# A graph network on one core: six blocks of the last count product summed in six PSUM banks, among the steps that make the last normalised rows

### Which function is being tuned?

```python
# third layer: mean over the cliques of a node, then a linear map
x = x + L2(h)          # out = (sum of x_clique[dst] over src) / count @ W.T + b
h = jnp.maximum(_layernorm(x, axis=-1), 0.0)
# fourth layer: a sum over edges into each node, then a gated unit
agg = jax.ops.segment_sum(m[src], dst, num_segments=n_nodes)    # m = (h @ W_in.T + b_in) @ W_msg
gi = agg @ W_ih.T + b_ih
gh = h @ W_hh.T + b_hh
...
x = x + (h_new @ W_out.T + b_out)
```

### What does the change do?

In the order that is taken for sorted edges, blocks 0 to 5 of the last count product are no longer made behind the loop. Six PSUM banks (0, 1, 4, 5, 6, 7) each hold the running sum of one of them; after the rows of step i are split into planes, TensorE multiplies source group i of all six blocks (84 matmuls), and lin3 runs up to two steps ahead. SyncE loads the six pieces of a step between its stores and loads of rows: two after the store of x, four after the store of the rows. Three of the six pieces lie in slots of the odd blocks, three in the unused part of agg; there is one copy of each. lin3 now waits until its bank pair has been read (lin3_read) in place of the new x. Behind the loop come block 6, with the last source group of the six among it, block 7, and then the blocks from 8 on as before. Blocks from 6 on use banks 2 and 3. VectorE copies the six sums out before it signals area_free3. Several semaphores are merged. The core of the diff:

```diff
+        def six_piece(b):
+            if b < IN_ODD:
+                return piece[:, 1, b]
+            return agg[:, SIX * TD + (b - IN_ODD) * W:SIX * TD + (b - IN_ODD + 1) * W].bitcast(F16).rearrange(
...
+                    if rows_stored:
+                        rows_stored()
+
+                def written():
                     sp.wait_ge(sem("rows_out"), NS * 16 + 16)
                     sp.wait_ge(sem("x_out"), NS * 16 + 16)
-                    sp.sem_inc(sem("rows_written2"), 16)
-
...
                 sp.wait_ge(sem("agg_done"), 3)
 
-            def finish_loading():
...
-                    load_piece(0, 0, k)
-                for k in range(FREE_ODD):
-                    load_piece(1, 1, k)
-
-                def between():
-                    load_piece(0, 0, SUBS - 1)
-                    for k in range(FREE_ODD, SUBS):
-                        load_piece(1, 1, k)
-
-                finish(between)
-
-            branch(sp, order, both(both(finish, edges_any(3)), summed_any), both(finish_loading, load_pieces(3)))
+            def load_six(i, blocks, first=False):
+                for b in blocks:
+                    if not first:
+                        sp.wait_ge(sem("six_used"), (i - 1) * SIX + b + 1)
+                        sp.sem_inc(sem("passed"), 1)
+                    sp.dma_start(six_piece(b).rearrange("p q n d -> p (q n d)"),
+                                 cells_dram[b, bass.ds(i, 1), :, :].rearrange("o p n -> p (o n)")).then_inc(
+                        sem(f"piece1_{b}"), 16)
+
+            def stage_loading():
+                load_x(0)
+                sp.wait_ge(sem("sums_made"), 2)
+                load_six(0, range(SIX), True)
+                step(0, True)
+                with sp.Fori(1, NS - 1) as i:
+                    step(i, True, lambda: load_six(i, range(2)), lambda: load_six(i, range(2, SIX)))
+
+                def last_rows():
+                    load_six(NS - 1, range(2))
+                    for k in range(SUBS):
+                        load_piece(SIX, 0, k)
+
+                step(NS - 1, False, last_rows, lambda: load_six(NS - 1, range(2, SIX)))
+                for k in range(SUBS):
+                    if k < SIX:
+                        sp.wait_ge(sem("six_used"), (NS - 1) * SIX + k + 1)
+                    load_piece(SIX + 1, 1, k)
+                written()
+
+            load_x, step, stage_any, written = stage(2, x_dram)
+            branch(sp, order, both(both(stage_any, edges_any(3)), summed_any), both(stage_loading, load_pieces(3)))
 
             sp.dma_start(hs[:], rows_of(rows_dram, 0)).then_inc(sem("h_in4"), 16)
...
-                        pe.wait_ge(sem("planes_ready3"), k + 1)
...
-                    for k in range(FREE_ODD):
-                        ready(1, k)
-                        products(1, k)
-                    ready(0, SUBS - 1)
-                    products(0, SUBS - 1).then_inc(sem("piece_used"), 1)
-                    for k in range(FREE_ODD, SUBS):
-                        ready(1, k)
-                        products(1, k).then_inc(sem("piece_used"), FREE_ODD + 1 if k == FREE_ODD else 1)
 
                 def multiply_block(b, par, i, cliques, first=False, width=NSUB, parts=2):
...
                         multiply_block(0, 0, 0, True, first=True)
                     else:
-                        multiply_pair()
-                        multiply_block(2, 0, 1, False)
-                    with pe.Fori(int(not cliques), L2B // 2 - cliques) as i:
+                        finish_six()
+                        multiply_block(SIX + 1, 1, SIX // 2, False)
+                        multiply_block(SIX + 2, 0, SIX // 2 + 1, False)
+                    with pe.Fori(0 if cliques else SIX // 2 + 1, L2B // 2 - cliques) as i:
                         multiply_block(i * 2 + 1, 1, i, cliques)
...
                 pe.wait_ge(sem("agg_staged"), i + NS + 1)
-
-                pe.wait_ge(sem("x_new"), i + 1)
+                pe.sem_inc(sem("passed"), 1)
+
+                pe.wait_ge(sem("lin3_read"), i + 1)
                 product(pB, [(agg_s, wt["WcT"][:])]).then_inc(sem("lin3"), 1)
+
+            def lin3_any():
+                with pe.Fori(0, NS) as i:
+                    lin3(i)
+
+            def six_products(i, first=False, last=False):
+                pe.wait_ge(sem("planes_ready3"), i + 1)
+                pe.sem_inc(sem("passed"), 1)
+                for b in range(SIX):
+                    pe.wait_ge(sem(f"piece1_{b}"), i * 16 + ODD_LOADS + 16)
+                    for j in range(SHS):
+                        for p in range(2):
+                            done = mm(p_six[b][:], planes[:, p, bass.ds(i * SHS + j, 1), :].rearrange("p o n -> p (o n)"),
+                                      six_piece(b)[:, :, j, :], start=(first and j == 0 and p == 0),
+                                      stop=(last and j == SHS - 1 and p == 1))
+                    done.then_inc(sem("six_used"), 1)
+
+            def lin3_among():
+                lin3(0)
+                lin3(1)
+                lin3(2)
+                pe.wait_ge(sem("fold_taken"), 3)
+                six_products(0, first=True)
+                with pe.Fori(1, NS - 2) as i:
+                    lin3(i + 2)
+                    six_products(i)
+                six_products(NS - 2)
 
             def rows_read():
                 pe.wait_ge(sem("x_new"), NS + 1)
 
-            branch(pe, order, both(rows_read, sum_any(3)), multiply(3))
+            branch(pe, order, both(both(lin3_any, rows_read), sum_any(3)), both(lin3_among, multiply(3)))
...
-                act.wait_ge(sem("x_new"), i + 1)
+                act.wait_ge(sem("lin3_read"), i + 1)
                 act.sem_inc(sem("passed"), 1)
                 for b in range(SB):
...
+            def take_six(rows_written):
+
+                def f():
+                    for b in range(SIX):
+                        dve.wait_ge(sem("six_used"), (NS - 1) * SIX + b + 1)
+                        V.tensor_scalar(agg[:, b * TD:(b + 1) * TD], p_six[b].rearrange("p q d -> p (q d)"), 1.0 / SCALE, None,
+                                        ALU.mult)
+                    rows_written()
+                return f
+
...
                 for b in range(SB):
-                    V.scalar_tensor_tensor(out=n3[:, b, :], in0=blocks(pB[:, 0:W])[:, b, :],
-                                           scalar=inv_cnt[:, bass.ds(i * SB + b, 1)], in1=blocks(r_s)[:, b, :],
-                                           op0=ALU.mult, op1=ALU.add)
+                    last = V.scalar_tensor_tensor(out=n3[:, b, :], in0=blocks(pB[:, 0:W])[:, b, :],
+                                                  scalar=inv_cnt[:, bass.ds(i * SB + b, 1)], in1=blocks(r_s)[:, b, :],
+                                                  op0=ALU.mult, op1=ALU.add)
+                last.then_inc(sem("lin3_read"), 1)
                 if not first:
```

More of the change, by code:

```diff
@@ L58 @@
 KD = 4
-FREE_ODD = 3
+SIX = 6
+IN_ODD = 3
 SPLIT_AT = 3
@@ L294, in build_gnn @@
         p_block = [ps[:, n * TILE:n * TILE + TD].rearrange("p (q d) -> p q d", d=SUBD) for n in range(2)]
+        p_even_odd = [ps[:, n * TILE:n * TILE + TD].rearrange("p (q d) -> p q d", d=SUBD) for n in (2, 3)]
+        p_six = [ps[:, n * TILE:n * TILE + TD].rearrange("p (q d) -> p q d", d=SUBD) for n in (0, 1, 4, 5, 6, 7)]
         p_flip = [ps[:, n * TILE:n * TILE + W] for n in (2, 4)]
@@ L336, in piece_count, with last_count @@
         def piece_count(l, par, i):
-            return i * 16 + layer_base(l) * 16 * (NBLK // 2 + 1 - par) + 16
+            return i * 16 + layer_base(l) * 16 * (NBLK // 2 + 1 - par - SIX // 2) + 16
+        ODD_LOADS = NBLK // 2 * 16
+        def last_count(par, k, i):
+            return piece_count(3, par, i) + (NS * 16 if par == 1 and k < SIX else 0)
         PIECE_CREDIT = 2 * SUBS
@@ L368, in stage, with load_x, step @@
                 x2 = row_slots[s]
-                sp.dma_start(slot(x2, 0), rows_of(source, 0)).then_inc(sem("x_in"), 16)
-                def step(i, more, between=None):
+                def load_x(i):
+                    sp.dma_start(slot(x2, i), rows_of(source, i)).then_inc(sem("x_in"), 16)
+                def step(i, more, x_stored=None, rows_stored=None):
                     sp.wait_ge(sem("x_seen"), i + 1)
@@ L379, in step, with stage_any @@
                     if more:
-                        sp.dma_start(slot(x2, i + 1), rows_of(source, i + 1)).then_inc(sem("x_in"), 16)
+                        load_x(i + 1)
                     sp.wait_ge(sem("x_new"), i + 2)
                     sp.dma_start(rows_of(x_dram, i), slot(x2, i)).then_inc(sem("x_out"), 16)
-                    if between:
-                        between()
+                    if x_stored:
+                        x_stored()
                     sp.wait_ge(sem("h_rows"), i + 1)
                     sp.dma_start(rows_of(rows_dram, i), slot(new_rows, i)).then_inc(sem("rows_out"), 16)
```

(120 more changed lines are left out.)

21 lines of the change are left out of this document (11 added, 10 removed).

### What did one profiled run look like?

The page is one execution under the profiler, slowest core; times in us unless marked ns, Lnnn a source line. Parts: engine busy times, 40 slices in busy tenths (PEclk is TensorE's granted clock), DMA queues, the critical chain, the costliest instruction groups (busy, mean ns, idle before and its releaser), DMA issues.

```text
span 2212.4 us, 62769 instructions
## 1 busy us (share of the span) xinstructions
PE 1962.4 (89%) x22393; PEld 1775.2 (80%) x22393; DVE 1515.3 (68%) x3127; ACT 1233.9 (56%) x3189; POOL 139.4 (6%) x120
## 2 busy tenths in 40 slices
PE   1139999999999999999998999999998628999997
PEld 1139999999999999999997777777887527888854
DVE  8388888888888888888885666667874571000066
ACT  5466666666666666666663888888985440000043
POOL 4700000000000000000000000000001250000011
PEclk7569999999999999999998999999999859999999
DMA  8312212212222122122224233333783158988722
GB/s 228 95 49 97 99 71 100 99 71 98 83 90 98 71 100 98 72 98 80 92 98 172 99 143 137 126 126 125 289 315 99 52 147 338 334 300 300 269 68 73
DMA packets 184480, 304.13 MB, mean 137 GB/s; under 512 B 12641, under 2 KB 135958, under 8 KB 184174
## 3 DMA queue, kind: packets, MB, share of 16 engines
q1 hardware_dynamic: 180506, 290.74, 37.5%
q0 software_dynamic: 3904, 12.50, 1.8%
HBM read 202.70 MB, written 100.48 MB: 137 GB/s over the span
## 4 chain that ended last, share of the span: by engine, by line
PE 79%; DVE 7%; ACT 5%; issue 4%; DMA 2%; DVEq 1%; SPq 1%; ACTq 0%; POOLq 0%; POOL 0%
PE ps L858 25%; PE ps L950 22%; PE ps L847 10%; PE ps L841 6%; PE ps L942 6%; PE ps L928 3%; PE ps L1119 2%; ACT edge_area L1255 1%; PE ps L1026 1%; DMA hs<-node_rows 1%; PE ps L1034 1%; ACT edge_area L1208 1%; DVE carry L1642 1%; DMA node_rows<-edge_area 1%; ACT edge_area L1417 1%
## 5 line engine op out<-in xcount | busy, mean ns | idle before, releaser
L1255 ACT CAST edge_area<-ps 128x392 f16<-128x392 f32 x784 | 405.3, 517 | 394.2 <-PE ps L841 394.2
L858 PE MATMUL ps<-big,rows_area 128*128 128x128 f32 x4802 | 576.9, 277 | 0.0
L858 PEld LDWEIGHTS ps<-big,rows_area 128*128 128x128 f32 x4802 | 552.1, 192 | 0.0
L847 PE MATMUL ps<-edge_area 128*128 128x98 f16 x6272 | 416.6, 208 | 0.0
L1261 ACT COPY big<-ps 128x392 f32<-128x392 f32 x784 | 414.6, 529 | 0.5 <-PE ps L847 0.3
L1738 DVE TENSOR_TENSOR edge_area<-lo_pair,carry 128x1024 f16<-128x1024 f16 x392 | 269.6, 688 | 129.7 <-PE ps L847 126.2
L847 PEld LDWEIGHTS ps<-edge_area 128*128 128x128 f16 x6272 | 331.1, 97 | 0.0
L841 PE MATMUL ps<-edge_area 128*128 128x98 f16 x3136 | 275.9, 209 | 19.1 <-DVE edge_area L1744 11.6
L950 PE MATMUL ps<-big,agg 128*128 128x256 f16 (+1 forms) x2450 | 279.7, 272 | 0.0
L950 PE MATMUL ps<-big,rows_area 128*128 128x256 f16 (+1 forms) x2450 | 264.4, 271 | 9.6 <-DMA big<-edge_counts 9.6
L950 PEld LDWEIGHTS ps<-big,rows_area 128*128 128x128 f16 x2450 | 236.4, 98 | 37.8 <-DMA big<-edge_counts 10.2
(11 more groups left out here) (248 smaller groups left out, 1815.9 us busy)
## 6 DMA issues: line engine op xcount, KB each, us to landing
big<-edge_counts SPq DMA_DIRECT2D x336, 448.0 KB, 5.0
edge_counts<-edge_area SPq DMA_DIRECT2D x49, 1568.0 KB, 5.6
hs<-node_rows POOLq DMA_DIRECT2D x14, 448.0 KB, 4.3
edge_area<-x_stream SPq DMA_DIRECT2D x14, 448.0 KB, 3.9
node_rows<-rows_area SPq DMA_DIRECT2D x1, 3136.0 KB, 12.5
agg_s<-node_rows SPq DMA_DIRECT2D x49, 64.0 KB, 4.9
agg_s<-in_x SPq DMA_DIRECT2D x49, 64.0 KB, 1.8
x_stream<-agg_s SPq DMA_DIRECT2D x49, 64.0 KB, 1.5
```

The source lines that it names most:

```text
L847: last = mm(pair_of(p_weight[s % 4], c), sources_of(slot, r, c), cells_of(oh, slot, r, c), start=(c == 0 and oh is oh_whi), stop=(c == 3 a ...
L858: last = mm(p_sum, h0[:, n, :], w32[:, par, n, :], start=(n == 0), stop=(n == NB - 1))
L1255: nc.scalar.copy(store_slot[:, par, :, cols], p_count[s % 2]).then_inc(sem("count_taken"), 1)
```

### What were the times without the change?

| What | us |
|---|---|
| Median of 3 runs | 2196.71 (2195.46 to 2198.11) |
| The profiled execution, its own time | 2214.04 |
| Its span in the profile | 2212.4 |
| TensorE (PE) busy | 1962.4 (89%) |
| VectorE (DVE) busy | 1515.3 (68%) |
| ScalarE (ACT) busy | 1233.9 (56%) |
| GpSimd (POOL) busy | 139.4 (6%) |
| Mean granted clock of TensorE | 0.947 |

### What was predicted before the run?

VectorE and ScalarE's serial chain was taken to bound the loop, TensorE the stretch behind it. 63.8 - 8.4 - 3 = 52 us less gave about 2145 us, plus 2 us for late pieces: 2147 us, range 2137 to 2168 us.

### What happened to the run time?

The kernel now needs 2.1% less time.

| | before | after |
|---|---|---|
| Median | 2196.58 us (4 runs) | 2148.65 us (4 runs, 2147.63 to 2152.32) |
| Ratio | | 0.9785, 95% interval 0.9774 to 0.9797 |
| The profiled execution, its own time | 2214.04 us | 2152.32 us |
| Its span | 2212.4 us | 2150.7 us |

The kernel is 47.9 us faster. The first profile of the kernel before has an opening that is some 17 us longer than in any other profile of this case, in code that the change leaves alone (the last experiment); that execution is not in the median. So the spans differ by more than the medians.

The account below looks back on a forecast made before the run.

Parts of the forecast that it names:

- the loss behind the loop: From the last new rows to the end of the first two blocks: 36 us becomes 39 us, 3 us lost.
- the loss in the loop: In the seven-block steps, added DMA lengthens each from 12.9 to 14.3 us: 1.4 us x 6 = 8.4 us lost.
- late pieces: An upward lean of 2 us on the summed time, for pieces that land late.
- 84 matmuls more fit: In a loop step, 9.1 us of added TensorE work plus its own 1.8 us, 10.9 us, fit in 12.9 us.
- 588 matmuls at 0.1085 us take 63.8 us off: Six blocks' matmuls move into the loop, taking 63.8 us off the stretch behind it.
- The mark for the last new rows: At the loop's end, 1819.7 us was taken as the start of the 36 us to the first two blocks' end.
- the slack: In a loop step, x rows land 1.3 us before VectorE turns to the next step at 1785.61 us.
- The way to the other side: In the loop, half-clock TensorE needs 21.6 us a step, late pieces hold queues; about 2202 us; slower by over 0.2%: 0.03.

Follow-up runs that it names:

- the last experiment: Second profiles of the kernel before and the changed kernel, both unchanged: spans 2197.4 and 2149.9 us.

### Why was the prediction right, and where its terms were wrong?

The time was forecast at 2147 us and came out at 2148.65 us, with the range of 2137 to 2168 us holding it. The main cause is the one that the prediction named: TensorE was idle for most of the loop that makes the last normalised rows, and work of six column blocks of the count product, which stood behind the loop, now fills that time. With no block moved and everything else of the change kept, the kernel takes 2201.1 us; with four blocks 2167.7 us; with six 2148.65 us. When the 504 matmuls that the first six steps took over were left out entirely, the kernel took 2150.8 us: with the loads in place, these matmuls are free where they stand now. The stretch from the last new x (VectorE's sum of the rows in the last of the seven steps) to the final stage fell from 266.4 to 220.4 us, and that 46.0 us is almost all of the 47.9 us gained.

Two terms of the sum were wrong, in opposite directions: the loss behind the loop was put 15.4 us too small, the loss in the loop 6.6 us too large, and another 2 us stood there for late pieces. With both as measured the sum is 63.8 - 1.8 - 18.4 = 43.6 us, and the time would have been forecast at about 2153 us. That the forecast came within 2 us is luck in part; the range holds either figure.

- **TensorE works 3.3 us of a step of 12.9 us, and 84 matmuls more fit.** Right. The clock rose from 0.5 to 1.00 in the loop as TensorE got 9.1 us more work a step, and the product of the step itself (14 matmuls) fell from 3.36 to 1.82 us.
- **588 matmuls at 0.1085 us take 63.8 us off.** The pace was right, but not all of them leave the stretch. A source group can be multiplied only when its rows have been split, so at the last new x 157 of the 588 were still to come: 73 of the sixth group and the 84 of the seventh. 431 had left, 46.8 us. The prediction put what comes back into its next term, and far too small.
- **From the last new rows to the end of the first two blocks took 36 us, and takes 39 us after: 3 us lost.** This is the step that failed. The mark for the last new rows, 1819.7 us, was the end of the second-last new x; the last one starts at 1831.14 us, and the two blocks were done 25 us later, at 1856.09 us. So the 36 us held the last step of the loop, in which TensorE is mostly idle, and the forecast laid 84 more matmuls and six more loads into idle time that is not behind the loop. After the change the same stretch, up to the end of block 7, is 43.4 us, so 18.4 us are lost and not 3. One half of it, 9.7 us, is a late start: block 6, the first whole block behind the loop, begins 10.95 us after the last new x where the first block began 1.28 us after it, for its first piece is requested 3.1 us after the last new x, where the one of the first block was requested 2.8 us ahead of it, and needs 7.67 us to land. The 73 matmuls of the sixth group run in this time and add under 2 us: with all products but the last group's left out the start was still 9.2 us after the last new x, and with no block moved, but the new order of loads kept, 6.15 us. The other half is the work from there on, 32.4 us in place of 23.7, with the 84 matmuls of the seventh group (9.2 us) in it. A mark off by one step of a loop moves a term by the length of that step, here 12 us.
- **1.4 us a step, 8.4 us lost in the loop.** The mechanism was right and the size was not: the loop grew by 1.8 us in all. The DMA engines were full, the x rows took 7.2 us to land in place of 4.1, and VectorE waited 1.9 to 2.8 us for them in the last four steps. But the slack was counted up to where VectorE turns to its next work. That work takes 1.90 us, and behind it VectorE had been idle 1.74 us for ScalarE. The slack of the load was thus about 1.3 + 1.7 = 3.0 us, and only what went beyond it lengthened a step. With the loads left out and all matmuls kept, the loop was 77.0 us, with the loads kept and the matmuls left out 79.5 us: the growth comes from the added loads. How much of it is the full DMA engines, and how much the place of the x load in the queue behind four pieces, no run tells apart.
- **The way to the other side, TensorE at half clock and late pieces in a queue that holds up the stores**, did not happen. In the loop TensorE waited under 1 us at a time for pieces, at full clock from the third step on; its one longer wait for a piece, 2.87 us, came behind the loop.

By stages the sum is: 46.0 us behind the loop, less 1.8 us in the loop, less 1.5 us ahead of it, and 0.4 us in the final stage, 43.1 us. A second profile of each kernel gives 46.7 us. The medians differ by 47.9 us. The 1 to 5 us between these were not located; they are of the size by which executions of one kernel differ (the stretch ahead of the loop alone took 77.9 and 80.2 us in two executions of the kernel before).

### What carries over to other kernels?

When a product behind a loop needs what the loop makes step by step, sum it in the loop over several accumulators at once, one source group a step, instead of one result at a time over all groups: here the engine that idles in the loop did it for nothing, as long as the loop waited for other engines. Count what can't be moved, the groups of the last step or two, because these come back behind the loop for every accumulator, and ask when the first load of the work behind the loop can be requested: here its late landing, and not the matmuls left over from the sixth step, set the start of that work. Count the slack of a load up to the instruction that ends the chain, over idle time that lies behind its first user, and check which step of a loop a mark belongs to before a term is built on it.

### What was not expected of the hardware?

- The DMA engines could run at a share of 1.02 for 26 us (343 GB/s) with x loads taking 7.2 us in place of 4.1 us, and the chain of the loop lost only 1.8 us in six steps.
- A low clock of about the same length cost 1.7 us in one execution and nothing in the other. In the first profile of the changed kernel an idle gap of 2.87 us was followed by a granted clock of 0.63, and the 84 matmuls behind it took 11.00 us, against 9.33 us in the kernel with the loads left out, where there was no gap. In the second profile the low clock (0.67) came behind an earlier gap of 2.79 us; 42 matmuls took 6.41 us in place of 4.75, and TensorE then waited for a piece all the same. In the first profile a gap of 2.79 us at that place had left the clock at 1.00, so gaps of one length are followed by either clock here.
- The opening of the kernel was some 17 us longer in one execution of eight profiled, though the same code runs there in all of them: up to 53.8 us they agree, and the next transposes of TensorE begin 30 us later in it, 12 us later in the seven others.
